# Tile stage of a fused rotation and transformer-layer kernel: gate rows made beside attention, the first group's operand split cut into six pieces, the first tiles' operations reordered

## What was changed

Three things in the tile stage. `gate_rows` leaves POOL's tiles 5 to 7 and runs after POOL's last tile; its bias rows are loaded later, into another buffer, under a semaphore of their own. `split_qk(0)` is no longer one block of six DVE operations in tile 8, but one operation after each of tiles 9 to 14 (`SPLIT_BESIDE`); for that DVE's tiles of the second batch are written out instead of looped. In the start of the stage ACT fills the slot of tile 2 before it modulates tile 0 and runs one Sqrt ahead of time, and DVE takes the mean and variance of tile 0 before it adds tile 1, and normalises tile 1 before it adds tile 2. DVE waits for the gate rows before it scales w1 into the memory that holds the bias rows.

```diff
--- before.py
+++ after.py
@@ -90,6 +90,7 @@
 RING_AT = {p: (kind, n) for pair in RING_PAIRS for kind, n, p in pair}
 
 
+SPLIT_BESIDE = {9: (0,), 10: (1,), 11: (2,), 12: (3,), 13: (4,), 14: (5,)}
 WEIGHT_SUMS = (24, 26, 28)
 WEIGHT_SCALES = (33, 34, 36, 38, 40, 42)
 
@@ -158,6 +159,7 @@
         x_cur = sb("x_cur", [P128, 2, H])
         eps_layer = sb("eps_layer", [P128, 1])
         eps_head = sb("eps_head", [P128, 1])
+        sqrt_out = sb("sqrt_out", [P128, 1])
         wqkv_low = sb("wqkv_low", [P128, 2, 3 * H], F16)
         g_row = sb("g_row", [P128, H])
         qkn = sb("qkn", [P128, GROUPS, TILES, 2, HG, HD])
@@ -301,8 +303,8 @@
         Kt = qk_mem[0:D, 640:896].rearrange("p (b i j) -> p b i j", b=B, i=2)
         bm_cols = qk_mem[:, 4288:4300].rearrange("p (s c) -> p s c", s=4)
         mod_row = qk_mem[:, 1024:1024 + 2 * H].rearrange("p (r f) -> p r f", r=2)
-        bm_row = qk_mem[:, 7424:7424 + 2 * H].rearrange("p (r f) -> p r f", r=2)
-        bo_row = qk_mem[:, 8352:8352 + 2 * H].rearrange("p (r f) -> p r f", r=2)
+        bm_row = arena2[:, 6144:6144 + 2 * H].rearrange("p (r f) -> p r f", r=2)
+        bo_row = arena2[:, 6144 + 2 * H:6144 + 4 * H].rearrange("p (r f) -> p r f", r=2)
         g_both = qk_mem[:, 2784:2784 + 2 * HD].rearrange("p (a d) -> p a d", a=2)
         w_sum = qk_mem[:, 3360:3360 + 3 * 32].rearrange("p (c h) -> p c h", c=3)
         xT_head = [qk_mem[0:KC, 4352:4352 + NC * T].rearrange("p (c t) -> p c t", c=NC),
@@ -313,7 +315,7 @@
         p_loaded, cond_loaded, x_loaded, wf_loaded = sem("p_loaded"), sem("cond_loaded"), sem("x_loaded"), sem("wf_loaded")
         wqkv_loaded, mod_loaded, row_loaded, proj_loaded = sem("wqkv_loaded"), sem("mod_loaded"), sem("row_loaded"), sem("proj_loaded")
         w1_loaded, w2_loaded = sem("w1_loaded"), sem("w2_loaded")
-        pt_loaded, fold_loaded, gate_loaded = sem("pt_loaded"), sem("fold_loaded"), sem("gate_loaded")
+        pt_loaded, fold_loaded, gate_loaded, gbias_loaded = sem("pt_loaded"), sem("fold_loaded"), sem("gate_loaded"), sem("gbias_loaded")
         rem_moved = sem("rem_moved")
 
         const_step, ident_ready, mask_ready, const_ready = sem("const_step"), sem("ident_ready"), sem("mask_ready"), sem("const_ready")
@@ -382,11 +384,11 @@
             for c in range(CHUNKS):
                 body(c, 2 * c, c // half, (c + 1) // half if c + 1 < CHUNKS else None)
 
+        def batches(t):
+            return {d: (t + d) // TILES if t + d < NT else None for d in range(4)}
+
         def tiles_of(eng, step):
 
-
-            def batches(t):
-                return {d: (t + d) // TILES if t + d < NT else None for d in range(4)}
 
             for b in range(B):
                 step(TILES * b, 0, batches(TILES * b))
@@ -438,10 +440,6 @@
             sp.dma_start(Pt_sb[:, :], P_t).then_inc(pt_loaded, 16)
             for a, g in enumerate((g_q, g_k)):
                 sp.dma_start(g_both[:, a, :], g.partition_broadcast(P128)).then_inc(row_loaded, 16)
-            for r, blk in enumerate((G_MSA, G_MLP)):
-                sp.dma_start(bm_row[:, r, :], b_mod[H * blk:H * blk + H].partition_broadcast(P128)).then_inc(row_loaded, 16)
-            for r, bias in enumerate((b_proj, b2)):
-                sp.dma_start(bo_row[:, r, :], bias.partition_broadcast(P128)).then_inc(row_loaded, 16)
             for b in range(B):
                 sp.dma_start(x_sb[:, TILES * b:TILES * b + TILES, :],
                              x[b].rearrange("(t p) f -> p t f", p=P128)).then_inc(x_loaded, 16)
@@ -459,6 +457,11 @@
                 for b in range(B):
                     at = (64, 32)[r] + b
                     sp.dma_start(gate[:, r, b, :], mod_row[at:at + 1, r, :].unsqueeze(1).broadcast_to([1, P128, H])).then_inc(gate_loaded, 16)
+
+            for r, blk in enumerate((G_MSA, G_MLP)):
+                sp.dma_start(bm_row[:, r, :], b_mod[H * blk:H * blk + H].partition_broadcast(P128)).then_inc(gbias_loaded, 16)
+            for r, bias in enumerate((b_proj, b2)):
+                sp.dma_start(bo_row[:, r, :], bias.partition_broadcast(P128)).then_inc(gbias_loaded, 16)
 
             where_shifted(sp, lambda: sp.wait_ge(row_done, ROW_TILES))
 
@@ -584,7 +587,7 @@
             masks(7)
             split_weights_qkv(2)
             rows_of_r()
-            pool.wait_ge(row_loaded, 16 * 6)
+            pool.wait_ge(row_loaded, 16 * 2)
             pool.tensor_tensor(g_both[:, 0, :], g_both[:, 0, :], g_both[:, 1, :], ALU.mult).then_inc(rows_ready, 1)
             pool.wait_ge(rows_ready, 1)
             pool.tensor_scalar(g_row[:, :].rearrange("p (h d) -> p h d", d=HD), g_both[:, 0, :].unsqueeze(1).broadcast_to([P128, NH, HD]),
@@ -634,9 +637,6 @@
                 k = qkn[:, 4 * batch[0]:4 * batch[0] + 4, bass.ds(t, 1), 1, :, :].rearrange("p g t h d -> p g (t h d)")
                 pool.wait_ge(qkn_ready, 2 * n + 2)
                 pool.tensor_tensor(k, k, g_row[:, :].rearrange("p (g f) -> p g f", g=4), ALU.mult).then_inc(kg_ready, 1)
-                if isinstance(n, int) and TILES - 3 <= n < TILES:
-                    for i in ((0,), (1,), (2, 3))[n - TILES + 3]:
-                        gate_rows(i // 2, i % 2)
                 if isinstance(n, int) and n in (NT - 2, NT - 1):
 
                     pool.wait_ge(v_kept, TILES)
@@ -658,6 +658,10 @@
             tiles_of(pool, step_a)
 
 
+            pool.wait_ge(gbias_loaded, 16 * 4)
+            for r in range(2):
+                for b in range(B):
+                    gate_rows(r, b)
             pool.wait_ge(v_kept, NT)
             with pool.Fori(0, GROUPS // 2 - 1) as i:
                 copy_v(2 * i + 2, 0)
@@ -823,13 +827,13 @@
                 act.activation(xT_h[0:PARTS * REM, j, 2, :], xT[0:PARTS * REM, j, 2, :], ACT.Copy).then_inc(cast_ready, 1)
 
             act.wait_ge(z0_ready, NT // 2)
-            for n in range(2):
-                fill_z(n, n)
+            for n in range(3):
+                fill_z(n, n % 2)
+            act.wait_ge(const_ready, 3)
+            act.activation(sqrt_out[:, :], eps_head[:, :], ACT.Sqrt)
             act.wait_ge(modcol_ready, 10)
             for n in range(2):
                 modulate(n, n, 0)
-                if n == 0:
-                    fill_z(2, 0)
                 cast(n, n)
 
             def step_a(n, j, batch):
@@ -1469,18 +1473,26 @@
             def tile_of(n):
                 return x_sb[:, bass.ds(n, 1), :].rearrange("p t f -> p (t f)")
 
-            def split_qk(g):
+            def split_piece(g, i):
 
                 src = qkn[:, bass.ds(g, 1), :, :, :, :].rearrange("p g t a h d -> p (g t) a h d")
                 part = [qk_split[:, :, :, :, HD * r:HD * r + HD] for r in range(PARTS)]
-                wait(dve, t_psum, HP * g)
-                for a in range(2):
-                    dve.tensor_copy(part[0][:, :, a], src[:, :, a]).then_inc(split_h, 1)
-
-                for a, low, high in ((0, 2, 1), (1, 1, 2)):
+                if i < 2:
+                    if i == 0:
+                        wait(dve, t_psum, HP * g)
+                    dve.tensor_copy(part[0][:, :, i], src[:, :, i]).then_inc(split_h, 1)
+                    return
+                a = i // 2 - 1
+                low, high = ((2, 1), (1, 2))[a]
+                if i % 2 == 0:
                     dve.wait_ge(split_h, 2 * g + 1 + a)
                     dve.tensor_tensor(part[low][:, :, a], src[:, :, a], part[0][:, :, a], ALU.subtract).then_inc(split_ready, 1)
+                else:
                     dve.tensor_copy(part[high][:, :, a], part[0][:, :, a]).then_inc(split_ready, 1)
+
+            def split_qk(g):
+                for i in range(6):
+                    split_piece(g, i)
 
             def rotated(n, j, stats_of=None):
                 dve.wait_ge(rot_ready, n + 1)
@@ -1537,13 +1549,18 @@
                 ins = dve.tensor_copy(qk_op[:, 1 - par, 1, h, :], ps[:, 2 * slot + 1, :].bitcast(F16))
                 ins.then_inc(op_ready, 1)
 
+            def first_mean(n, j):
+                dve.wait_ge(stats_ready, n + 1)
+                mean_and_variance(j)
+
             rotated(0, 0)
-            rotated(1, 1, 0)
-            normalise(0, 0, 1)
-            mean_and_variance(1)
+            first_mean(0, 0)
+            rotated(1, 1)
+            first_mean(1, 1)
+            normalise(0, 0)
+            normalise(1, 1)
             rotated(2, 0)
-            normalise(1, 1, 2)
-            mean_and_variance(0)
+            first_mean(2, 0)
             normalise(2, 0)
 
             def step_a(n, j, batch):
@@ -1560,12 +1577,22 @@
                 head_norms(n, n - TILES * batch[0], j, batch[0])
                 if after:
                     normalise(n + 3, 1 - j)
-                if isinstance(n, int) and n == TILES:
-
+                if isinstance(n, int) and n > TILES:
                     dve.wait_ge(kg_ready, TILES)
-                    split_qk(0)
-
-            tiles_of(dve, step_a)
+                    for i in SPLIT_BESIDE.get(n, ()):
```

(14 more changed lines are left out.)

## The computation

```python
U, _ = jnp.linalg.qr(P)                       # 288 x 64
R = expm(skew(silu(cond) @ W.T + b))          # 64 x 64 per batch
z = x @ U
x = x + (z @ R - z) @ U.T
mod = swish(c) @ w_mod + b_mod
sh_msa, sc_msa, g_msa, sh_mlp, sc_mlp, g_mlp = split(mod, 6)
qkv = (_ln(x) * (1 + sc_msa) + sh_msa) @ w_qkv + b_qkv
q, k = _ln(q, g_q), _ln(k, g_k)               # over the 18 features of a head
o = softmax(q @ k.T * HD ** -0.5) @ v         # 16 heads
x = x + g_msa * (o @ w_proj + b_proj)
h = gelu((_ln(x) * (1 + sc_mlp) + sh_mlp) @ w1 + b1)
x = x + g_mlp * (h @ w2 + b2)
```

## Where the time went without the edit

| what | value |
|---|---|
| time, median of 3 runs (range) | 617.91 us (617.58 to 619.79) |
| profiled execution: own time / span | 619.6 us / 617.9 us |
| PE busy | 561.8 us (91%) |
| PE weight load busy | 297.5 us (48%) |
| DVE busy | 305.4 us (49%) |
| ACT busy | 394.0 us (64%) |
| POOL busy | 178.2 us (29%) |
| chain that ended last | PE 67%, ACT 14%, issue 9%, DVE 5%, POOL 3% |

### Its profile

The page is one execution under the profiler, slowest core; times in us unless marked ns, Lnnn a source line. Parts: engine busy times, 40 slices in busy tenths (PEclk is TensorE's granted clock), DMA queues, the critical chain, the costliest instruction groups (busy, mean ns, idle before and its releaser), DMA issues.

```text
span 617.9 us, 12910 instructions
## 1 busy us (share of the span) xinstructions
PE 561.8 (91%) x4532; PEld 297.5 (48%) x4532; DVE 305.4 (49%) x1052; ACT 394.0 (64%) x669; POOL 178.2 (29%) x353
## 2 busy tenths in 40 slices
PE   5999998579969899999999999999966999999997
PEld 3667776345645421313232322222123777777786
DVE  3788766327867610404040404041824766666763
ACT  0003100146746799999999999999954565665554
POOL 5535410136876300000000000010024465455430
PEclk9999999998988899999999999999995999999999
DMA  8829018100000000003000000020000000000000
GB/s 180 213 67 286 6 9 30 6 2 1 1 1 2 1 1 0 3 0 107 1 0 0 0 0 0 0 86 1 0 2 1 11 21 12 21 21 20 21 11 30
DMA packets 10762, 18.09 MB, mean 29 GB/s; under 512 B 2137, under 2 KB 8857, under 8 KB 10426
## 3 DMA queue, kind: packets, MB, share of 16 engines
q1 hardware_dynamic: 10714, 17.46, 12.9%
HBM read 14.44 MB, written 2.36 MB: 27 GB/s over the span
## 4 chain that ended last, share of the span: by engine, by line
PE 67%; ACT 14%; issue 9%; DVE 5%; POOL 3%; ACTq 1%; DMA 0%; DVEq 0%; SPq 0%; POOLq 0%
ACT arena L860 12%; PE ps L1210 10%; PE ps L1337 9%; PE ps L1326 8%; PE ps L1197 7%; PE ps L954 3%; PE ps L1132 3%; PE ps L940 3%; PE ps L1143 2%; PE ps L982 2%; PE ps L956 2%; PE ps L1304 2%; PE ps L1115 2%; PE ps L1218 1%; PE ps L1327 1%
## 5 line engine op out<-in xcount | busy, mean ns | idle before, releaser
L860 ACT ACTIVATE arena<-ps 128x1024 f32<-128x1024 f32 x256 | 238.2, 1064 | 6.6 <-PE ps L1197 4.9
L1210 PE MATMUL ps<-arena,v_op 128*32 128x512 f32 x1024 | 137.0, 608 | 0.5 <-ACT arena L860 0.5
L1197 PE MATMUL ps<-arena 64*128 64x512 f16 x512 | 89.6, 387 | 15.2 <-ACT arena L860 9.7
L1197 PEld LDWEIGHTS ps<-arena 64*128 64x128 f16 x512 | 21.6, 93 | 127.8 <-ACT arena L860 91.2
L1326 PE MATMUL ps<-arena 128*128 128x256 f16 x432 | 58.1, 275 | 3.2 <-DVE arena L1701 3.2
L1575 DVE COPY o_acc<-ps 128x512 f32<-128x512 f32 x16 | 11.1, 692 | 97.2 <-PE ps L1210 97.2
L648 POOL COPY v_op<-v_all 128x576 f32 (+1 forms) x8 | 5.4, 669 | 181.2 <-PE ps L1210 181.2
L1337 PE MATMUL ps<-arena 128*128 128x288 f16 x288 | 56.7, 286 | 0.0
L911 ACT ACTIVATE arena<-ps,b_sb 128x256 f32<-128x256 f32 x72 | 33.5, 465 | 29.5 <-PE ps L1327 28.6
L1705 DVE TENSOR_TENSOR arena<-arena 128x256 f16<-128x256 f32 x72 | 33.7, 468 | 31.5 <-ACT arena L914 30.4
L1326 PEld LDWEIGHTS ps<-arena 128*128 128x128 f16 x432 | 40.6, 98 | 13.7 <-issue 6.6
(11 more groups left out here) (223 smaller groups left out, 991.7 us busy)
## 6 DMA issues: line engine op xcount, KB each, us to landing
arena<-in_W_fold SPq DMA_DIRECT2D x1, 2304.0 KB, 17.6
x_sb<-in_x SPq DMA_DIRECT2D x2, 1152.0 KB, 14.9
out<-arena SPq DMA_DIRECT2D x16, 144.0 KB, 1.8
arena<-in_w_mod SPq DMA_DIRECT2D x1, 1944.0 KB, 11.3
qkn<-in_w SPq DMA_DIRECT2D x1, 1296.0 KB, 6.2
qkn<-in_x_t SPq DMA_DIRECT2D x1, 1152.0 KB, 7.6
v_all<-in_x_t SPq DMA_DIRECT2D x1, 1152.0 KB, 22.2
qkn<-in_w SPq DMA_DIRECT2D x1, 1152.0 KB, 5.9
```

Source lines behind the costliest of these rows:

```text
L860: act.activation(prob[:, u % 8, :], ps[:, 2 * slot_of(u):2 * slot_of(u) + 2, :].rearrange("p a q -> p (a q)"), ACT.Exp, scale=HD ** -0.5). ...
L1197: mm = pe.matmul(bank(slot, e), qk_op[rows, 1 - par, 1, h, P128 * kt:P128 * kt + P128], qk_op[rows, 1 - par, 0, h, 512 * a:512 * a + 512], ...
L1210: mm = pe.matmul(ps[32 * h:32 * h + 32, 6 + a, :], v_op[:, par, kt, h, :], prob[:, (2 * w + h // 2) % 8, 512 * (h % 2):512 * (h % 2) + 512 ...
```

## Expected

Closely chained engines bound the tile stage, its beat broken twice: 8.5 us excess, 6.3 after charges of 1.8 and 0.4. Adding 2.8 (order) and 0.9 (Sqrt) makes 10.0 us off 617.9: 608 us, range 604.5 to 612.5.

## On the chip

Run time went down by 1.6%.

The changed kernel takes 609.03 us (median of 4 runs, 607.96 to 610.85) against 617.75 us (617.35 to 619.79) for the kernel before: ratio 0.9842, 95% interval 0.9814 to 0.9871. The profiled execution took 608.34 us with a span of 606.6 us. The runs of one kernel in this comparison scatter by 2.4 and 2.9 us, and the profiled run of before (619.6 us) lies at the upper end of its scatter, so the two spans differ by 11.3 us where the medians differ by 8.7 us.

A forecast was written before the change was run, and what follows sets the result against it.

The forecast's parts named there:

- new order of the first tiles: Start of tile stage: tile 1's normalising can follow tile 0's modulation; 3.2 us, of which 2.8 reach the stage's end.
- first Sqrt ahead of time: Start of tile stage: the first Sqrt takes 1.28 us on the chain; done ahead, about 0.9 us goes.
- two late tiles: Tile stage, 167.15 to 181.99 us: 14.8 us instead of 8.2, from POOL's gate rows and DVE's split; 6.6 us excess.
- cost of the six pieces: Split on DVE, tile stage: 1.8 us charged, plus 0.4 us for the last piece just ahead of attention's first transposes.
- low clock behind the block: Tile stage: three more tiles take 14.2 us instead of 12.3 at granted clock 0.66 behind the gap; 1.9 us excess.
- The beat: Tile stage: with nothing in the way, DVE adds a rotated tile every 4.1 us.
- What was given back: After the tile stage: attention and what follows should only shift.

## Review

### Why the prediction was right, and which terms were off

The main cause of the measured gain (8.7 us between medians, ratio 0.9842) is that the stage of 16 tiles got shorter, by 12.8 us between the profiles of before and after (by 10.7 us with a second profile of the changed kernel); the 247.3 us from the stage's end to the first projection read, attention, kept their length to 0.1 us. Four parts of the change took idle time out of the stage: the gate rows, the split of the first group, the order of the first tiles and the table load. Inside the stage:

| term | predicted | found | where it is read |
|---|---|---|---|
| new order of the first tiles | 2.8 us | 2.6 us | tile 5 is added at 143.06 us with only the Sqrt moved, at 140.49 with the order too; 2.1 us of it stand between tiles 1 and 2 (4.10 us in every profile with the new order, 6.21 in those without) |
| first Sqrt ahead of time | 0.9 us | 1.3 us | tile 3 to tile 4 takes 4.33 us instead of 5.67 |
| two late tiles (gate rows and block) | 6.6 us | 6.7 us | 3.6 us for the gate rows (tile 10 to 12 in 11.25 us instead of 14.84 with them alone moved), 3.1 us for the block (7.17 us instead of 4.08 with the gate rows away) |
| cost of the six pieces | -2.2 us | -1.1 us | 0.1 us in tiles 12 to 15, 0.9 us at the stage's end |
| low clock behind the block | 1.9 us | 0, 1.5 or 3.1 us | tiles 12 to 15 in 12.75, 14.2 or 15.9 us with the same block |

(A tile's number counts the adding operations of DVE, from 0 to 15. The block is the split of the first group's q and k, six DVE operations at a stretch; half pace is a matmul every 0.24 us instead of every 0.12 us.) Between the two profiles the sum closes: 9.5 us without the last row, 1.5 us of low clock behind the block, and at the start 1.4 us of low clock and 0.4 us of half pace make 12.8 us.

- *The beat and the two late tiles* were read rightly: POOL's lateness with the gate rows cost 3.6 us, the block of six operations 3.1 us. With the gate rows alone moved the kernel took 616.22 us against 619.59 (ratio 0.9956); with the start alone changed 612.65 us (0.9914); with the pieces alone 617.54 us (0.9984, no change within its interval). Together these give 0.9855, and the whole measured 0.9842 and, in a later set of runs, 0.9806. The start is the largest part.
- *The pieces* were charged too dearly: 2.2 us, and they cost 1.1. It was reckoned that DVE had only 0.25 us to spare before the next tile. Three pieces stand there, but tiles 12 to 15 take 12.88 us with them and 12.75 us without, so the beat took them up. The 0.9 us stand where the prediction put 0.4: the last piece is ahead of attention's first transposes. With the block put back into the changed kernel it took 611.56 us against 608.37.
- *The clock term is the step that failed in its reason.* The prediction took the 1.9 us of stretched tiles behind the block as a fixed cost of the hole, and against a beat of 4.1 us. Those three tiles take 12.75 us at full clock, not 12.3, so only 1.5 of the 1.9 us were clock. With the same block they took 12.75 us with the gate rows alone moved, with the start alone changed and with the Sqrt alone moved, 14.2 us in the kernel before, and 15.9 us with the block put back into the changed kernel; with the split in pieces but the gate rows in place they took 14.65 us. The low clock did come with the start alone changed (0.71 over 170 to 175 us) and with the Sqrt alone moved (0.50 over 175 to 180 us), but while DVE was held by POOL's lateness and the block anyway; with the gate rows alone moved it did not come at all, although PE was idle for about 3 us. So two things differ between these executions: whether a stretch at 1.2 GHz follows the hole, and whether it lies where it costs. They are of different kernels, one profile each; how much of it repeats for one kernel isn't shown, but the prediction's fixed cost falls.
- *At the start* it is alike. Of the 5.7 us by which tile 5 came earlier between the profiles, about 1.4 are a low stretch at 140 to 145 us that the changed kernel doesn't have, and about 0.4 a shorter run of half pace in the first tiles. The load's 1.3 us depend on the pace too: where PE was at half pace until 138.9 us, it had work until the load was over, no low stretch followed, and tile 3 to 4 took 6.15 us; with the load away and half pace until 136.2 us it took 6.10 us. In the four profiles with the load away and full pace by then it took 4.32 or 4.33 us.
- *What was given back:* the prediction had everything after the stage only shift. 1.5 us of the 12.8 went in the first MLP chunk, where the low clock of the projection reached 5 to 6 us into dense matmuls. No part of the change touches that place, and the loss differs between executions: from the stage's end to the kernel's end it is 406.3 us before, 407.8 and 406.8 us in the two profiles of the changed kernel, and 406.0 us with the block put back into it.

So the terms outside the low stretches sum to 2.6 + 1.3 + 6.7 - 1.1 = 9.5 us, against 2.8 + 0.9 + 6.6 - 2.2 = 8.1 us predicted; the 1.9 us of clock brought the prediction to 10.0 us. That 608 us came within 1.1 us of the measured 609.03 us is luck in part: the pieces were charged too dearly, a clock term that isn't fixed was taken as sure, and a loss in the MLP was left out, and these partly cancel.

The medians differ by 8.7 us in the first comparison and by 12.4 us in the later one, on both sides of 9.5. Most of that is the kernel before, whose runs lie in two groups, 617.2 to 618.2 us and 619.3 to 621.0 us (14 and 17 of 31 runs): its median was 617.75 us once and 620.78 us once, the changed kernel's 609.03 and 608.37 us. Its one profile is of the upper group, so what parts the groups isn't shown; that the low stretches do is a guess.

Idle time on PE stood ahead of each low stretch in the stage, but no run held the work still and took only the idle time away, so the link is read from the traces and not shown by itself. The executions near 620 us with only the Sqrt moved were not profiled.

The Trainium skill ("TensorE: Matmul & The Clock Gate", Part 1) calls the cold start run-variable: the same kernel shows different numbers of cold matmuls from run to run. The two profiles of the changed kernel agree: half pace ends at 131.6 us in one and at 136.2 us in the other.

### What to carry to other kernels

In a software pipeline of several engines with a steady beat, look for the two or three steps where the beat breaks, and ask which engine's side work stands there; moving it to a stage where that engine is idle returned all that it had cost here (3.6 us, for 6.4 us of work), and cutting a block that cost 3.1 us into single operations left 1.1 us of it. An activation table load belongs in a wait, also when it is only 1.3 us. Look at all runs of the kernel you compare with: where they lie in two groups 2 us apart, a median says which group had the majority, and a profile shows one of the two. Count a clock that falls behind a hole as a chance, with both ends in the range, and compare several runs of a kernel before a term of 1 to 2 us is given to it.

### What the runs showed of the hardware

The granted clock in the profile's rows reads 1.00 from 118 to 140 us in every kernel, while the first matmuls of the stage are issued at half pace, until 131 to 139 us in the eight profiles. The pace of like matmuls (0.24 against 0.12 us) is what the tile times follow there, and the column doesn't show it.

POOL and DVE slowed each other down here. In the changed kernel POOL's gate rows run beside DVE's split of the second group. POOL's timeline:

```profile
203.54 1.42 POOL L610 TENSOR_TENSOR gate_bias<-gate,arena 128x288 f32<-128x288 f32 x1
...
207.51 0.80 POOL L610 TENSOR_TENSOR gate_bias<-gate,arena 128x288 f32<-128x288 f32 x1
```

DVE's timeline of the changed kernel:

```profile
202.73 0.90 DVE L1491 COPY arena<-arena 128x576 f16<-128x576 f16 x1
```

and of the kernel before, where POOL is idle:

```profile
214.29 0.30 DVE L1483 COPY arena<-arena 128x576 f16<-128x576 f16 x1
```

The float16 copy takes three times as long, the gate row up to 1.8 times as long. The Trainium skill ("GPSIMD Engine Reference", Specifications) says that the engine's SBUF interfaces are shared with VectorE and contend with DVE instructions that have two SBUF inputs or run in a mode with two ports. The trace agrees on the contention; in which mode the copy ran it doesn't show. It cost nothing here: attention kept its length to 0.1 us.

The table load took 1.28 us, and taking it off the chain saved 1.3 us where PE was at full pace. The Trainium skill ("ScalarE: Activation LUTs", What ACT_TABLE_LOAD costs) gives about 1283 ns for the load, which agrees, and a drain of about 1380 ns more for a switch, which this saving doesn't show.
